# Flamingo cross-attention layer with FFN: a head pair's scores for the maxima in two 64-row halves of TensorE, one reduction for both

**Trace summary.** One profiled execution on the slowest core, in us unless ns is written; L12 is line 12 of the kernel. 1 busy time (PEld: TensorE's weight loads), 2 busy tenths in 40 slices (PEclk: granted clock), 3 DMA queues, 4 the chain that ended last, 5 costly groups with the idle time before them and its releaser, 6 DMA issues.

```text
span 1105.9 us, 20672 instructions
## 1 busy us (share of the span) xinstructions
PE 1088.8 (98%) x7648; PEld 972.5 (88%) x7648; DVE 526.6 (48%) x1299; ACT 408.3 (37%) x797; POOL 329.7 (30%) x474
## 2 busy tenths in 40 slices
PE   5999999999999999999999999999999999999998
PEld 5787988989899898998989889898998989988888
DVE  5764554545445454454544545455454544544422
ACT  2243443423334243342433334234343333424332
POOL 3733521322323242241422404223132332212241
PEclk7555555555555555555555555555555555555555
DMA  6645231222312123131231403324122231200000
GB/s 189 187 124 140 78 99 31 74 69 74 99 52 71 52 74 99 52 95 28 74 98 52 117 14 83 82 64 110 42 61 70 74 99 52 63 24 10 2 10 17
DMA packets 47797, 80.27 MB, mean 73 GB/s; under 512 B 10997, under 2 KB 30802, under 8 KB 47698
## 3 DMA queue, kind: packets, MB, share of 16 engines
q1 hardware_dynamic: 47378, 78.18, 26.4%
q10 hardware_dynamic: 320, 0.77, 0.3%
HBM read 30.49 MB, written 11.01 MB: 38 GB/s over the span
## 4 chain that ended last, share of the span: by engine, by line
PE 97%; SPq 1%; DVE 1%; DMA 0%; POOL 0%; issue 0%; ACT 0%; POOLq 0%
PE P L951 48%; PE S L980 13%; PE OT L1010 12%; PE T L992 12%; PE P L1036 4%; PE TR L1019 2%; PE TR L1095 2%; PE TR L1026 1%; PE TR L1078 1%; PE TR L1063 1%; SPq L430 1%; PE TR L966 1%; DMA CTRAW<-in_ctxT 0%; DVE NEGM L783 0%; POOL CT_LO L591 0%
## 5 line engine op out<-in xcount | busy, mean ns | idle before, releaser
L783 DVE TENSOR_REDUCE NEGM<-S 112x1 f32<-112x375 f32 x512 | 272.3, 542 | 186.5 <-PE S L980 181.9
L703 ACT ACTIVATE PROBS<-T 125x448 f32<-125x448 f32 x384 | 204.2, 543 | 208.1 <-PE T L992 199.7
L980 PE MATMUL S<-KS,QS 96*112 96x376 f32 x512 | 239.6, 484 | 1.7 <-DVE NEGM L783 1.7
L992 PE MATMUL T<-QS,KS 98*125 98x224 f32 x768 | 209.1, 376 | 0.0
L992 PEld LDWEIGHTS T<-QS,KS 98*125 98x125 f32 x768 | 169.6, 244 | 22.9 <-issue 7.1
L1010 PE MATMUL OT<-PROBS,VA 125*17 125x112 f32 x3072 | 140.1, 364 | 0.0
L980 PEld LDWEIGHTS S<-KS,QS 96*112 96x112 f32 x512 | 118.3, 239 | 19.1 <-issue 10.2
L1010 PEld LDWEIGHTS OT<-PROBS,VA 125*17 125x17 f32 x3072 | 107.4, 128 | 21.0 <-issue 9.3
L606 POOL CAST HT_HI<-HG 128x224 fp32r<-128x224 f32 x124 | 45.9, 370 | 256.5 <-ACT HG L729 255.1
L729 ACT ACTIVATE HG<-P,B 128x224 f32<-128x224 f32 x128 | 57.3, 447 | 123.2 <-PE P L951 123.2
L951 PE MATMUL P<-W_HI,HT_LO 128*112 128x256 f32 x256 | 98.9, 386 | 0.0
(11 more groups left out here) (112 smaller groups left out, 1817.5 us busy)
## 6 DMA issues: line engine op xcount, KB each, us to landing
KS<-KHI SPq DMA_DIRECT2D x124, 188.0 KB, 3.0
KS<-KLO SPq DMA_DIRECT2D x128, 94.0 KB, 2.7
CTRAW<-in_ctxT SPq DMA_DIRECT2D x32, 375.0 KB, 3.3
QS<-q_parts SPq DMA_DIRECT2D x96, 112.0 KB, 3.1
X<-in_x SPq DMA_DIRECT2D x16, 224.0 KB, 3.6
q_parts<-QHI SPq DMA_DIRECT2D x32, 112.0 KB, 2.3
q_parts<-QLO SPq DMA_DIRECT2D x32, 112.0 KB, 2.3
out_y<-X SPq DMA_DIRECT2D x16, 224.0 KB, 3.5
```

The costliest lines, as they stand in the source:

```text
L703: act.activation(PT[0:KN, k, pp * 4 * SQ:(pp + 1) * 4 * SQ], T_BANK[i % 2][0:KN, 0:4 * SQ], ACT.Exp, scale=SCALE).then_inc(exp_done, 1)
L783: dve.tensor_reduce(NEGM[:, b.par, col:col + 1], S_BANK[i % 2][0:SQ, 0:SK], AX.X, ALU.max, negate=True).then_inc(max_done, 1)
L980: pe.matmul(S_BANK[i % 2][0:SQ, 0:SKP], QS[0:96, b.gpar, i % 2, i // 2, b.j * SQ:(b.j + 1) * SQ], KS[0:96, b.ring, i // 2, :], start=True, ...
L992: mm = pe.matmul(T_BANK[i % 2][0:KN, r * 2 * SQ:(r + 1) * 2 * SQ], KS[0:98, prv.ring, pair, k * KN:(k + 1) * KN], QS[0:98, prv.gpar, :, pa ...
```

**Timings so far.**

| | before |
|---|---|
| median of 3 runs | 712.13 us (710.31 to 717.64) |
| profiled execution, its span from the first to the last instruction | 1105.9 us |
| granted TensorE clock in it, mean | 0.556 |
| TensorE matmul busy | 1088.8 us, 98% |
| TensorE weight load busy | 972.5 us, 88% |
| VectorE busy | 526.6 us, 48% |
| ScalarE busy | 408.3 us, 37% |
| GpSimd busy | 329.7 us, 30% |

**Reference program.**

```python
x = x + tanh(g_xattn[0]) * xattn(layernorm(x), ctx, ctx, wq, bq, wk, bk, wv, bv, wo, bo)
x = x + tanh(g_ffn[0]) * ffn(layernorm(x), router_w, w1, b1, w2, b2)

# xattn: 16 heads of depth 16; q (32, 112, 256), ctx (32, 375, 256), float32
qh, kh, vh = split(q @ wq + bq), split(k @ wk + bk), split(v @ wv + bv)
logits = einsum('bhqd,bhkd->bhqk', qh, kh) / sqrt(16)
out = einsum('bhqk,bhkd->bhqd', softmax(logits), vh)
return merge(out) @ wo + bo

# ffn: softmax router over 8 experts, top 2 renormalised; all experts share w1, w2
return (gelu(x @ w1 + b1) @ w2 + b2) * sum_of_top2_weights
```

**Patch.** Before, `QS` and `KS` held for each head pair 96 rows: rows 0 to 31 with the high parts of Q, the low parts of K, rows 32 to 95 with the high parts of K against the interleaved high and low parts of Q. Head 0 of a pair has its parts in rows 0 to 15 and 32 to 63, head 1 in rows 16 to 31 and 64 to 95, with zeros of `QS` elsewhere, and a matmul of `s` took all 96 rows. After, the low part of K for head 1 is also put in rows 96 to 111, and head 1's high part of Q goes there. So head 0 lies in rows 0 to 63 and head 1 in rows 64 to 111. The rows of the maxima and of the ones move from 96 and 97 to 112 and 113; the ones are written once, by a DMA, instead of by four memsets.

A stage `s` is now one pair of heads: two matmuls, one in each half of the rows, into two neighbouring banks, and one reduction over both banks. There are 8 such stages in a step where there were 16, all use the same two banks, and pair i waits until the maxima of pair i - 1 have been taken. The table of stages keeps the place of the pair's first or second `s` and drops the other.

```diff
-        NEGM = sb("NEGM", [SQ, 2, NH])
+        NEGM = sb("NEGM", [SQ, 2, 2, NPAIR])
-        S_BANK = [ps("S0"), ps("S1")]
+        S_BANKS = ctx.enter_context(nc.psum_tensor("S", [128, 2, 512], F32))
@@ move_k (DMA queue)
             for p in (0, 2, 1, 3):
                 slots = KS[32 if high else 0:96 if high else 32, b.ring, DC * p:DC * (p + 1), :]
                 part = (KHI if high else KLO)[32 * p:32 * p + 32, :, :].rearrange("p c n -> p (c n)").bitcast(F32)
+                if not high:
+
+                    engine.dma_start(KS[96:96 + DH, b.ring, DC * p:DC * (p + 1), :].rearrange(
+                                         "p c n -> p (c n)").bitcast(F32), part[DH:2 * DH]).then_inc(klo_moved, 16)
@@ stack_q (DMA queue)
-                    for first, step, part in ((DH * hh, 1, 0), (32 + 2 * DH * hh, 2, 0), (33 + 2 * DH * hh, 2, 1)):
+                    for first, step, part in ((96 * hh, 1, 0), (32 + 2 * DH * hh, 2, 0), (33 + 2 * DH * hh, 2, 1)):
@@ ones
+                    if op == "ones":
+                        sp.wait_ge(ones_done, 1)
+                        sp.dma_start(KS[M_ROW:M_ROW + 2, :, :, :].rearrange("p r n k -> p (r n) k").bitcast(F32),
+                                     ONES.unsqueeze(1).to_broadcast([2, RING * NPAIR, SKP])).then_inc(ones_moved, 16)
-                    if op == "on":
-
-                        slot = b.k + 1
-                        pool.wait_ge(*latest[0])
-                        pool.memset(KS[96:98, slot, :, :].bitcast(F32), 1.0).then_inc(ones_done, 1)
-                        pool.wait_ge(ones_done, slot + 1)
@@ VectorE
-                        dve.wait_ge(s_ready, b.count(16, i + 1))
+                        dve.wait_ge(s_ready, b.count(NPAIR, i + 1))
                         if i == 0 and past(b.count(1, -1)):
                             dve.wait_ge(mt_ready, b.count(1, -1))
-                        col = NPAIR * (i % 2) + i // 2
-                        dve.tensor_reduce(NEGM[:, b.par, col:col + 1], S_BANK[i % 2][0:SQ, 0:SK], AX.X, ALU.max,
+                        dve.tensor_reduce(NEGM[:, b.par, :, i], S_BANKS[0:SQ, :, 0:SK], AX.X, ALU.max,
                                           negate=True).then_inc(max_done, 1)
@@ TensorE
-                        if past(b.count(16, i - 1)):
-                            pe.wait_ge(max_done, b.count(16, i - 1))
-                        pe.matmul(S_BANK[i % 2][0:SQ, 0:SKP], QS[0:96, b.gpar, i % 2, i // 2, b.j * SQ:(b.j + 1) * SQ],
-                                  KS[0:96, b.ring, i // 2, :], start=True, stop=True).then_inc(s_ready, 1)
+                        if past(b.count(NPAIR, i)):
+                            pe.wait_ge(max_done, b.count(NPAIR, i))
+                        for hh, rows in enumerate((slice(0, 64), slice(64, 64 + 3 * DH))):
+                            mm = pe.matmul(S_BANKS[0:SQ, hh, 0:SKP], QS[rows, b.gpar, hh, i, b.j * SQ:(b.j + 1) * SQ],
+                                           KS[rows, b.ring, i, :], start=True, stop=True)
+                        mm.then_inc(s_ready, 1)
@@ TensorE, st: the rows of its operands
-                                           KS[0:98, prv.ring, pair, k * KN:(k + 1) * KN],
-                                           QS[0:98, prv.gpar, :, pair, prv.j * SQ:(prv.j + 1) * SQ],
+                                           KS[0:M_ROW + 2, prv.ring, pair, k * KN:(k + 1) * KN],
+                                           QS[0:M_ROW + 2, prv.gpar, :, pair, prv.j * SQ:(prv.j + 1) * SQ],
@@ the table of stages, its two regular rows
-    """st.5+1 dh.0+2 s.11+1 n2+1 dn.0+2 st.6+1 wo+1 x2n+2 st.7+1 s.12+1 st.8+1 dh.1+2 st.9+1 dn.1+2 kd.0+1
-       x2t s.13+1 st.10+1 s.14+1 kd.1+1 ql+1 k.0 k.1 s.15+1 st.11+1 lo.0 rt pv.0+1 pv.1+1 xn rx rw.0 rw.1
-       pv.2+1 mt cl+1 pv.3+1 rw.2 rw.3 s.0 up.0 m s.1 up.1 s.2 up.2 lo.1 s.3 au+1 up.3 s.4 up.4 lo.2 s.5
-       kd.0 up.5 s.6 lo.3 lo.4 up.6 s.7 xl n1 ct s.8 up.7 s.9 v.2+1 ct-1 st.0 s.10 st.1 kd.1 s.11 rw.4 v.0
-       s.12 lo.5 xt s.13 v.1 cl st.2 s.14 st.3 v.2 lo.6 rw.5 st.4 s.15 ol+1 rw.6 q.0 st.5 s.0-1 st.6 q.1""",
-    """mt st.7+1 s.1 st.8+1 s.2 k.0 st.9+1 st.10+1 s.3 k.1 st.11+1 pv.0+1 pv.1+1 pv.2+1 l1-1 pv.3+1 m s.4
-       au+1 rw.7+1 s.5 st.0 v.0 n2+1 s.6 st.1 s.7 v.1 st.2 st.3 s.8 s.9 n1 wo+1 st.4 s.10 qs+1 lo.7+1 xb+2""")]
+    """st.5+1 dh.0+2 s.5+1 n2+1 dn.0+2 st.6+1 wo+1 x2n+2 st.7+1 st.8+1 dh.1+2 st.9+1 dn.1+2 kd.0+1
+       x2t s.6+1 st.10+1 kd.1+1 ql+1 k.0 k.1 s.7+1 st.11+1 lo.0 rt pv.0+1 pv.1+1 xn rx rw.0 rw.1
+       pv.2+1 mt cl+1 pv.3+1 rw.2 rw.3 up.0 m s.0 up.1 up.2 lo.1 s.1 au+1 up.3 up.4 lo.2 s.2
+       kd.0 up.5 lo.3 lo.4 up.6 s.3 xl n1 ct up.7 s.4 v.2+1 ct-1 st.0 st.1 kd.1 s.5 rw.4 v.0
+       lo.5 xt s.6 v.1 cl st.2 st.3 v.2 lo.6 rw.5 st.4 s.7 ol+1 rw.6 q.0 st.5 s.0-1 st.6 q.1""",
+    """mt st.7+1 st.8+1 k.0 st.9+1 st.10+1 s.1 k.1 st.11+1 pv.0+1 pv.1+1 pv.2+1 l1-1 pv.3+1 m
+       au+1 rw.7+1 s.2 st.0 v.0 n2+1 st.1 s.3 v.1 st.2 st.3 s.4 n1 wo+1 st.4 qs+1 lo.7+1 xb+2""")]
```

More of the change, by code:

```diff
@@ L46 @@
 LAG = 4
+M_ROW = 112
 LAST_PAIR = NB - GB
@@ L81 @@
+    """mt st.7+1 st.8+1 k.0 st.9+1 st.10+1 s.1 k.1 st.11+1 pv.0+1 pv.1+1 pv.2+1 l1-1 pv.3+1 m
+       au+1 rw.7+1 s.2 st.0 v.0 n2+1 st.1 s.3 v.1 st.2 st.3 s.4 n1 wo+1 st.4 qs+1 lo.7+1 xb+2""")]
 SPECIAL = {k: stages(text) for k, text in (
     (-3, """"""),
-    (-2, """zp zq zr ld.3 zi wk ld.2 zh cx wq l1 xn tg ld.1 wv k.0 k.1 xt ct v.0 bo ka.0 ld.0 l1-2 q.0 ld.5 q.1
+    (-2, """on zp zq zr ld.3 zi wk ld.2 zh cx wq l1 xn ones tg ld.1 wv k.0 k.1 xt ct v.0 bo ka.0 ld.0 l1-2 q.0 ld.5 q.1
        xn-2 xt-2 ld.4 ld.6 v.1 w.0 v.2"""),
@@ L85 @@
     (-1, """k.0 l1-3 ct v.0 wl xn-3 lw.0 k.1 q.0-1"""),
[L86 to L103, removed]
@@ L104 @@
-    (32, """st.5+1 s.11+1 n2+1 pv.0+1 st.6+1 s.12+1 st.7+1 s.13+1 wo+1 s.14+1 st.8+1 st.9+1 s.15+1 x2n+2 dh.0+2
+    (0, """s.0 cl+3 q.1 zy v.1+1 s.1 s.2 v.2+1 s.3 k.0 s.4 k.1 s.5 ld.7 qs+2 v.0
+       ct xl s.6 v.1 w.1 s.7 kd.1+2 ql+1 v.2 cl+2 s.0-1 """),
+    (1, """mt zo kd.0+2 v.0 zv s.1 v.1 kd.1+2 ct s.2 xt-1 st.0 xb+2 st.1 s.3 cl+2 wr k.0
+       st.2 qs+1 lw.1 s.4 st.3 k.1 st.4 kd.0+1 q.0-1 cl+1 st.5 s.5 m q.1-1 st.6 w.2 lw.2 pv.0
+       ct-1 s.6 st.7 st.8 s.7 v.2"""),
+    (2, """mt pv.1+1 s.0 pv.2+1 s.1 st.9+1 st.10+1 s.2 kd.1+2 ql+1 st.11+1 cl+1 st.0 s.3
+       st.1 st.2 s.4 pv.3+1 w.3 au+1 s.5 st.3 v.0 st.4 s.6 v.1 st.5 st.6 s.7 k.0 w.4
+       s.0-1 """),
@@ new lines @@
+    (3, """mt kd.1+2 m+1 st.7+1 k.1+1 lw.3 st.8+1 v.2+1 st.9+1 kd.0+2 s.1 n1+1 xl+1 pv.0+1 st.10+1
+       st.11+1 pv.1+1 w.5 st.0 st.1 s.2 pv.2+1 pv.3+1 n2+1 ct au+1 lw.4 st.2 s.3 k.0 st.3 st.4
+       cl+1 n1 k.1 st.5 w.6 s.4 st.6 pv.0 qs+1 wo+1 s.5 n2 m lw.5 v.0 wo st.7 st.8 pv.1 s.6
+       st.9 x2n+1 v.1 kd.0+1 s.7 st.10 kd.1+1 lw.6 v.2 st.11 x2t-1 s.0-1 pv.2 pv.3 w.7"""),
+    (4, """mt lo.0 l1 up.0 up.1 rt lo.1 lo.2 ql+1 s.1 up.2 au+1 up.3 lo.3 up.4 s.2 k.0 lo.4 k.1
+       s.3 lw.7 kd.0+1 n1 up.5 up.6 ct s.4 up.7 kd.1+1 v.0 st.0 xn s.5 st.1 n2 v.1 st.2 lo.5
+       s.6 rx st.3 xt xb+3 st.4 xl pv.0 m s.7 st.5 st.6 s.0-1 q.0 q.1 lo.6"""),
@@ L105 @@
+    (5, """mt cl+2 st.7+1 st.8+1 k.0 rw.0+1 lo.7+1 st.9+1 st.10+1 rw.1+1 l1-1 rw.2+1 rw.3+1 k.1 s.1 ct
+       st.11+1 kd.0+1 kd.1+1 cl+1 pv.1+1 pv.2+1 pv.3+1 au+1 v.2+1 s.2 st.0 st.1 v.0 m s.3 st.2
+       st.3 rw.4+1 wo+1 st.4 qs+1 n1 rw.5+1 rw.6+1 s.4 xb+2 v.1 rw.7+1 """),
+    (32, """st.5+1 s.5+1 n2+1 pv.0+1 st.6+1 st.7+1 s.6+1 wo+1 st.8+1 st.9+1 s.7+1 x2n+2 dh.0+2
        mt pv.1+1 pv.2+1 x2t st.10+1 st.11+1 dn.0+2 rt st.0 st.1 rx dh.1+2 st.2 rw.0 rw.1 rw.2 rw.3 st.3 au+1
@@ L301, in build @@
         ones_done = sem("ones_done")
+        ones_moved = sem("ones_moved")
         tanh_done = sem("tanh_done")
@@ L376, in build @@
         N_REST = 1 + 2 + 1 + 4
+        ONES = AU[0:2, 0:SKP]
         TURNED = TR[:, 0:DC * TOK].rearrange("p (c n) -> p c n", c=DC)
@@ L487, in step @@
                         held(sp, sp_passed, (mhi_done, prv.count(1, 1)))
-                        sp.dma_start(QS[96:97, prv.gpar, :, :, cols].bitcast(F32), MHI[:, :].bitcast(F32)).then_inc(m_loaded, 16)
+                        sp.dma_start(QS[M_ROW:M_ROW + 1, prv.gpar, :, :, cols].bitcast(F32), MHI[:, :].bitcast(F32)).then_inc(m_loaded, 16)
                         held(sp, sp_passed, (mlo_done, prv.count(1, 1)))
-                        sp.dma_start(QS[97:98, prv.gpar, :, :, cols].bitcast(F32), MLO[:, :].bitcast(F32)).then_inc(m_loaded, 16)
+                        sp.dma_start(QS[M_ROW + 1:M_ROW + 2, prv.gpar, :, :, cols].bitcast(F32), MLO[:, :].bitcast(F32)).then_inc(m_loaded, 16)
                     if op == "ql" and nxt.exists:
@@ L556, in step @@
                                            base=0, pattern=[[-1, 128]], channel_multiplier=1).then_inc(ident_done, 1)
+                    if op == "on":
+                        pool.memset(ONES, 1.0).then_inc(ones_done, 1)
                     if op == "zr":
@@ L789, in step @@
                         if past(nn.count(64)):
```

(18 more changed lines are left out.)

**Estimate beforehand.** The prediction took TensorE to bound the kernel where the change acts. Net 72 - 8 - 9 = 55 us of 1105.9, 5.0%, became 35 us of the timed 712.13: 677 us, range 652 to 702.

**Effect.** Change in run time: +9.1%.

The kernel after the change takes 777.19 us (775.48 to 779.23), the kernel before 713.48 us (710.31 to 717.64). The ratio is 1.091 (95% interval 1.0856 to 1.0964): 9% slower.

A forecast was written before the change was run, and what follows sets the result against it.

The forecast's parts named there:

- the two stream together: Score matmuls of a pair, in rows 0 to 63 and 64 to 111, writing two banks: they can stream at the same time.
- half of the score matmuls' time is gone: Score matmuls for the maxima on TensorE: full overlap removes half of 144 us, 72 us of the profiled span.
- second weight load that isn't hidden: Second weight load of a pair on TensorE: if not hidden, it takes back part of the saving, put at 8 us.
- The evidence by analogy: PROBS matmuls in four 32-column groups: 43 ns from one to the next, where one lasts 364 ns; rows taken to behave alike.
- a pair that waits for the reduction of the pair before: Single pair of banks: pair i+1 waits until pair i is reduced, about 1.5 us after its start; 9 us in the profile.
- The gain on VectorE: Reductions on VectorE: 512 of 542 ns become 256 of about 0.93 us, gaining some 35 us off the path.
- The scale: Whole kernel: the net 5.0% of the profiled 1105.9 us taken as the same share of the timed 712.13 us, 35 us.

**Why the prediction was wrong.**

The forecast was 677 us, 5% faster; measured are 777 us, 9% slower (before: 713 us). By steps:

**The main cause, missed: entering and leaving the 64-row halves costs more than the overlap saves.** The forecast reckoned that the two matmuls of a pair stream together, and that this halves the time of the score matmuls. The first half of that is right. With each pair issued twice, the kernel took 0.17 us more for each pair in its steady part (818 us in all), which is one stream of 376 columns at full clock and not two; with both matmuls put in one half, again 0.17 us more. But the matmuls around a pair use all rows. Ahead of a pair, the last of them holds TensorE for 0.20 us instead of 0.12, the pair itself for 0.36 us where its stream is 0.17, and the first matmul behind it for 0.21 us instead of 0.10. With both matmuls over all rows and all else as after the change, the kernel took 750.5 us: the halves cost 27 us, 4% of the time. In 24 steady batch items, all at full clock, they cost 22.8 us, 0.12 us a pair: 10.5 us in the matmuls ahead of the 192 pairs and 17.5 us in the first ones behind, less 5.2 us in the pairs. With the 0.17 us of stream that the overlap does save, a visit to the halves so costs 0.29 us. The three places above add up to more, 0.37 us; the mean is lower because some pairs pay nothing ahead (their neighbour works in column groups and crosses a border anyway), and because a part of the price stands where TensorE would have waited: it waited 10.3 us for the reductions with the halves, and 19.0 us over all rows.

The weight loads are the visible part. Between matmuls over all rows the next weights come during the matmul ahead; across the border of the halves none does: the pair's weights, and those of the matmul behind it, are loaded only as each starts. How much of the 0.29 us is these loads and how much is something else at the border wasn't separated.

The step that failed is the one from "the two stream together" to "half of the score matmuls' time is gone", with 8 us for a "second weight load that isn't hidden" as its only price. The second load costs nothing that can be seen (both sets are loaded in 0.17 us); it is the first one, and the matmuls on both sides, which the forecast put at nothing. 0.29 us in 256 pairs is about 74 us, against 44 us (0.17 us in 256 pairs, 6.2% of 713) saved. The saving itself was sized well as a share: 72 of 1105.9 us is 6.5%. But its working read a row loosely: two score matmuls in 0.51 us are 0.26 us each and not 0.28, which would make the saved half 65 us of the profile.

The Trainium skill, "TensorEngine Tiling (Array Packing)", section "Key Properties", states that going from one tiling mode to another, not just to another tile, drains the TensorE. The traces agree that a border has a price of its own: 0.36 us for two matmuls, 0.53 us for four without a border between them. "TensorE: Matmul & The Clock Gate", also in the Trainium skill, section "The mechanism", states that a weight load which targets a row group without a conflict, or the background weight buffer, is pulled ahead of matmuls in flight. Here loads are pulled ahead between matmuls over all rows (a load at 398.76 us for a pair at 398.88), and at the border of the halves none is (a load at 411.88 us for a pair at 411.88).

**The evidence by analogy was misread.** The forecast took the PROBS matmuls, in four groups of 32 columns, as a sign that parts of the array work together. They do, and rows behaved as columns do, as the forecast assumed. But 96 of them stand in one row, so the border is crossed twice for 96 matmuls. It had its price there too: two `T` matmuls ahead of them hold TensorE for 0.31 us in the kernel before at full clock (279.24 to 279.55 us), two ahead of a `P` for 0.21 us (282.41 to 282.62). What was to be asked of this row is the time up to the first and behind the last, not the mean of 96. (The 4.13 us that the forecast took up to the next start are the row's duration; the next start comes 4.07 us on, which changes nothing.)

**Undersized: one reduction that releases both banks at once.** The forecast gave 9 us to a pair that waits for the reduction of the pair before. It costs 22 us: with the layout of before, one reduction of 750 columns makes it 747.4 us, two reductions that each release their own bank 725.2 us. The 1.5 us from a pair's start to its release were read right (333.11 to 334.60 us in one place); what was too small is how often, and for how long, no other work fills them. For the 938 ns of the reduction neither bank is free; with two reductions the first bank comes free half-way, and the kernel before took its two banks in turn. About 10 us of it are in 24 steady items, 9.0 of them where TensorE stands ahead of a pair. The rest lies while the pipeline fills and in items 28 to 31, and a part of that is a lower granted clock with one reduction (0.93 against 1.00 ahead of item 4), which may itself follow from the waits. The gain on VectorE, forecast at 35 us, is 13 us less busy time by these two kernels. It was rightly left out of the sum: the kernel with less VectorE time is the slower one.

**Missed: the order.** The pair side by side, with everything else as before but for the one write of the ones, is 1.5% slower than the kernel before (1.0093 to 1.0208), 11 us. 5.4 us of it are in the steady items at full clock; in items 28 to 31 a lower granted clock (0.91 against 1.00) has a part in it. Which of its places costs that, and how much the write of the ones takes, wasn't separated. The extra moves of K lie within what the runs can't tell from nothing (about 3 us).

**The scale.** All times were taken from a profile at a clock of 0.556, and the net share was carried over to 712 us. There TensorE is slow and VectorE isn't, so waits for VectorE look smaller than they are: at that clock the reductions had 186.5 us of idle time ahead of them, at full clock 55.6 us, with nearly the same 541 ns each, and TensorE waited 1.7 us for them against 3.8. The share of the score matmuls carried over (13% in both), the slack did not.

The sum of what was measured: order 11, one reduction 22, rows and moves 3, halves 27: 63 us of the 64. The kernels differ from one to the next by one of these steps, so the terms have to add up; each is the price of its step on top of those named before it. In the 24 steady items, where no clock has a part, they are 5.4, 10.3, nothing and 22.8 us of 38.2: the halves are the largest in either count.

**What to carry to other kernels.**

Splitting the array's rows pays by the visit, not by the matmul: count how often the order goes from all rows to halves and back, put 0.29 us on each round trip, and compare it with the columns that overlap in one visit (0.17 us for 376 here). As an estimate from these figures, two pairs of this size in one visit would win 0.34 against 0.29 us, if their banks allow it; that wasn't tried. And one instruction over two banks saves an engine a fixed cost but frees both banks late; where two banks take turns, that takes the turn away. If a profile's granted clock is well below that of the timed runs, take a second profile before reading slack in it.

**What was not expected of the hardware.**

Matmuls in separate 64-row halves overlap in full: a second one behind the first costs nothing that can be seen (0.17 us for two, against 0.34 us over all rows), and so does the loading of their two sets of weights. The price is all at the border: 0.08 us in the matmul ahead, 0.19 us in the pair beyond its stream, and 0.1 us in the first matmul behind it. It is the same whether one or two pairs stand between (0.36 us for one, 0.53 for two). An execution can also run for its whole length near half the clock and be taken for the typical one: one profile of the kernel before shows 0.556 and 1105.9 us, another 0.995 and 707.9 us.
